# Prologue of an audio block: constants in two parts, attention over two more PSUM banks, the first fetched rows later

### What is the reference?

```python
scores = einsum('bnf,fo->bn', x, score_proj)
_, top_idx = top_k(scores, 375)                       # L0_tok
h = take(x, top_idx) * sigmoid(take(scores, top_idx))
q, k, v = split(layernorm(h) @ qkv_w + qkv_b)         # 8 heads of 8
a = softmax(q * scale @ k.T + rpb_table[rel_idx])
h = h + (a @ v) @ proj_w + proj_b
y = layernorm(h)                                      # L0_ffn, 8 heads of 64
# product keys: 2 x 64 sub-keys of 32 a head, the best 16 of each, then the best 16 sums
w = softmax(final_scores); ind = final_indices + head * 4096
k = sum(w * keys_table[ind]);  v = sum(w * values_table[ind])
h = h + causal_attention(y @ Wq, k, v) @ Wo
```

### What was edited?

Three parts, all ahead of the first dense slot. (1) Eleven constants are written first; the others follow GpSimd's first score product, and TensorE, VectorE and ScalarE no longer wait for all of them. The transposes of the sub-keys, their copies and the scaling of the query weights move behind the scores and ranks. (2) In the prologue the attention scores and the transposes of the weights alternate between two banks each, the value products have two banks of their own, and two waits on TensorE are left out. (3) The 32 fetches leave the prologue; the first batch's dense stage takes all 96, from slot 0 instead of 6 on, beside the next batch's first 32.

```diff
-def select_steps():
+def select_steps(deep=False):
+    back = 2 if deep else 1
...
-                s += [("T", ("qk", g, n), (.4, .4, .16)[n % NT] + (.65 if n > 1 else 0.), *((("p", g, n - 1), ("pt_lo", g, n - 2)) if n else (("k", g),)))]
+                free = [("k", g)] if n < back else [("p", g, n - 1)] * (not deep) + [("pt_lo", g, n - 2)]
+                s += [("T", ("qk", g, n), (.4, .4, .16)[n % NT] + (.65 if n > 1 else 0.), *free)]
             if n:
-                s += [("T", ("pt", g, n - 1), .33, ("p", g, n - 1), ("pt_lo", g, n - 2))]
+                s += [("T", ("pt", g, n - 1), .33, ("p", g, n - 1), ("pt_lo", g, n - 1 - back))]
...
 def lanes_of(kind):
 
     lanes = [("combo", n // NC, combo_steps(n), max(8 * n - 14, 0), 8 * n - 4) for n in range(1, NC + (kind != "last"))]
-    lanes += [("fetch", 0, FETCH_LATE, *FETCH_SLOTS[0])]
+    lanes += [("fetch", 0, FETCH, 0, FETCH_SLOTS[0][1]) if kind == "first" else ("fetch", 0, FETCH_LATE, *FETCH_SLOTS[0])]
...
 def prologue_order():
 
-    lanes = [("front", 0, FRONT), ("top", 0, topk_steps(0)), ("front", 1, front_part(0)), ("front", 1, front_part(1)), ("fetch", 0, FETCH_EARLY)]
+    deep = select_steps(deep=True)
+    lanes = [("front", 0, deep), ("top", 0, topk_steps(0)), ("front", 1, front_part(0)), ("front", 1, deep[PARTS[1]:PARTS[2]])]
...
+        def in_prologue(b, gr):
+
+            return b == 0 or (b == 1 and gr == 0)
+
+        def qk_bank(b, gr, n):
+            return s_bank[0] if in_prologue(b, gr) and n % 2 else fa
+
+        def pt_bank(b, gr, n):
+            return s_bank[1] if in_prologue(b, gr) and n % 2 else fb
+
+        def pv_banks(b, gr):
+            return (kv_bank, s_bank[2]) if in_prologue(b, gr) else fa2
...
+        N_WEIGHTS = 16 * 16
+        N_FIRST = 16 * 2
...
             load_x(0)
+            sp.dma_start(w_score[:, :], score_proj.rearrange("f o -> (o f)").partition_broadcast(TP)).then_inc(first_loaded, 16)
+            sp.dma_start(rel_tab[:, :], rpb).then_inc(first_loaded, 16)
             s = weights_loaded
-            sp.dma_start(w_score[:, :], score_proj.rearrange("f o -> (o f)").partition_broadcast(TP)).then_inc(s, 16)
-            sp.dma_start(rel_tab[:, :], rpb).then_inc(s, 16)
...
-            for m in (ident, ident16, identb, flip, causal, sel):
+            for m in (ident, flip):
                 made(g.memset(m[:], 0.0))
+            made(g.affine_select(out=ident[:, :], in_=ident[:, :], compare_op=ALU.not_equal, fill=1.0, base=0,
+                                 pattern=[[-1, 128]], channel_multiplier=1))
+            made(g.affine_select(out=flip[:, :], in_=flip[:, :], compare_op=ALU.not_equal, fill=1.0, base=-126,
+                                 pattern=[[1, 127]], channel_multiplier=1))
+            made(g.memset(ext[:, 0:123], 0.0))
             made(g.memset(ties[:, 0:6 * TP], -TIE))
             made(g.memset(ties[:, 6 * TP:], 0.0))
+            tri = ties[:, 5 * TP:6 * TP]
+            made(g.affine_select(out=tri, in_=tri, compare_op=ALU.is_gt, fill=0.0, base=0,
+                                 pattern=[[-1, TP]], channel_multiplier=1))
             made(g.memset(half[:, :], -0.5))
             made(g.memset(shift[:, :], -SHIFT))
             made(g.memset(xnT[64:65, :], 1.0))
-            made(g.memset(ext[:, 0:123], 0.0))
-            for m in (ident, ident16, identb):
-                made(g.affine_select(out=m[:, :], in_=m[:, :], compare_op=ALU.not_equal, fill=1.0, base=0,
...
+            def later_constants():
+                made(g.iota(ranks_row[:, :], [[1, PICKED]], base=0, channel_multiplier=0, allow_small_or_imprecise_dtypes=True))
+                for m in (ident16, identb, causal, sel):
+                    made(g.memset(m[:], 0.0))
...
             def score_mul(b):
-                if isinstance(b, int) and b == 0:
-                    pool.wait_ge(weights_loaded, N_WEIGHTS)
+                if b == 0:
+                    pool.wait_ge(first_loaded, N_FIRST)
                 after(pool, "front", "T", "pick", NT - 1, b=b - 1)
                 pool.wait_ge(x_loaded, b * 16 + 16)
                 g.tensor_tensor(xw[:, :, :], xin[:, :, :], w_score[:, :].unsqueeze(1).broadcast_to([TP, XT, DIM]), ALU.mult).then_inc(fG, 1)
+                if b == 0:
+                    later_constants()
...
@@ -758,6 +784,8 @@
                 after_alone(pool, "front", "V", "ranks", b=b)
                 if t == 0:
                     after_alone(pool, "front", "T", "pv_end", 1, b=b - 1)
+                if b == t == 0:
+                    pool.wait_ge(const_pe, 2)
                 g.tensor_scalar(hot[:, t, :], ranks_row[:, :], rank[:, t:t + 1], None, ALU.is_equal).then_inc(fG, 1)
...
-            pe.wait_ge(weights_loaded, N_WEIGHTS)
-            pe.wait_ge(const_pool, CONSTS)
-            mm(fa[0:HEADS, 0:127], rel_tab[:, :], flip[:, :], start=True, stop=True).then_inc(const_pe, 1)
-            for q in range(2):
-                for gr in range(2):
-                    last = tr(fb[:, (q * 2 + gr) * 64:(q * 2 + gr) * 64 + 64], attn[0:64, q * 256 + gr * 128:q * 256 + gr * 128 + 128], ident[0:64, 0:64])
-            last.then_inc(const_pe, 1)
-            pe.wait_ge(const_dve, 2)
-            pe.wait_ge(const_act, 1)
-            pe.wait_ge(heads_scaled, 6)
+            pe.wait_ge(first_loaded, N_FIRST)
+            pe.wait_ge(const_pool, FIRST_CONSTS)
+            mm(s_bank[0][0:HEADS, 0:127], rel_tab[:, :], flip[:, :], start=True, stop=True).then_inc(const_pe, 1)
+
+            def transposed_keys():
+                pe.wait_ge(weights_loaded, N_WEIGHTS)
+                for q in range(2):
+                    for gr in range(2):
+                        last = tr(s_bank[2][:, (q * 2 + gr) * 64:(q * 2 + gr) * 64 + 64], attn[0:64, q * 256 + gr * 128:q * 256 + gr * 128 + 128], ident[0:64, 0:64])
+                last.then_inc(const_pe, 1)
...
                 pe.wait_ge(*reached("front", "V", "score", b=b))
@@ -844,6 +872,8 @@
                 for t in range(XT):
                     last = tr(fa2[t // 3][0:TP, t % 3 * TP:t % 3 * TP + TP], score[:, t:t + 1].broadcast_to([TP, TP]), ident[0:TP, 0:TP])
                 last.then_inc(fT, 1)
+                if b == 0:
+                    transposed_keys()
...
             def qk_proj(which, bank):
                 def f(b, gr):
                     if which == 0:
+                        if b == gr == 0:
+                            pe.wait_ge(heads_scaled, 6)
                         if gr == 0:
                             pe.wait_ge(*reached("front", "V", "v_lo", b=b))
...
-            def pv(gr, n):
+            def pv(b, gr, n):
 
                 hh, it = n // NT, n % NT
                 at = 384 + it * 32 + hh % 2 * 2 * DH
-                o = fa2[hh // 2][0:TP, at:at + 2 * DH]
+                o = pv_banks(b, gr)[hh // 2][0:TP, at:at + 2 * DH]
...
-                else:
+                elif not in_prologue(b, gr):
                     pe.wait_ge(*reached("front", "A", "p", gr, n - 1, b=b))
                 if n >= 2:
                     pe.wait_ge(*reached("front", "V", "pt_lo", gr, n - 2, b=b))
-                    pv(gr, n - 2)
+                    pv(b, gr, n - 2)
+                bank = qk_bank(b, gr, n)
                 k0 = 32 * hh
                 if b == gr == n == 0:
                     pe.wait_ge(hankel_loaded, 16 * HEADS)
-                last = mm(fa[0:TP, 0:PICKED], qT[k0:k0 + 3 * DH, it * TP:it * TP + TP], kT[k0:k0 + 3 * DH, :], start=True, stop=True)
+                    pe.wait_ge(const_dve, 2)
+                    pe.wait_ge(const_act, 1)
+                last = mm(bank[0:TP, 0:PICKED], qT[k0:k0 + 3 * DH, it * TP:it * TP + TP], kT[k0:k0 + 3 * DH, :], start=True, stop=True)
...
-                else:
+                elif not in_prologue(b, gr):
                     pe.wait_ge(*reached("front", "V", "pt_lo", gr, n - 1, b=b))
                 for jt in range(NT):
-                    last = tr(fb[0:TP, jt * TP:jt * TP + TP], prob[:, n % 2, jt * TP:jt * TP + TP], ident[0:TP, 0:TP])
+                    last = tr(pt_bank(b, gr, n)[0:TP, jt * TP:jt * TP + TP], prob[:, n % 2, jt * TP:jt * TP + TP], ident[0:TP, 0:TP])
...
+                if b == n == 0:
+                    pe.wait_ge(const_pool, CONSTS)
...
-            act.wait_ge(const_pe, 2)
-            act.wait_ge(zeroed, 2)
...
-            last.then_inc(const_act, 1)
-            act.wait_ge(const_pool, CONSTS)
+            act.wait_ge(const_pool, FIRST_CONSTS)
+
+            def spread_keys():
+                act.wait_ge(const_pe, 2)
+                act.wait_ge(zeroed, 2)
...
+                            last = nc.scalar.activation(w_keys[32 * hh:32 * hh + 32, q * 2 + gr, hh, :], s_bank[2][32 * hh:32 * hh + 32, at:at + 64], ACT.Copy)
+                last.then_inc(const_act, 1)
 
             def eneg(b):
                 act.wait_ge(*reached("front", "V", "score", b=b))
                 after(act, "front", "V", "den", b=b - 1)
```

(123 more changed lines are left out.)

### Where does the old version spend its time?

One profiled execution on the slowest core, in us unless ns is written; L12 is line 12 of the kernel. 1 busy time (PEld: TensorE's weight loads), 2 busy tenths in 40 slices (PEclk: granted clock), 3 DMA queues, 4 the chain that ended last, 5 costly groups with the idle time before them and its releaser, 6 DMA issues.

```text
span 4614.5 us, 74147 instructions
## 1 busy us (share of the span) xinstructions
PE 4271.4 (93%) x21782; PEld 2683.8 (58%) x21782; DVE 3953.2 (86%) x15818; ACT 3211.5 (70%) x8049; POOL 2556.0 (55%) x2788
## 2 busy tenths in 40 slices
PE   4548999999999999999999999999999999999998
PEld 3335665656566565656656565665656566565555
DVE  2458899999999999999999989999999999989874
ACT  1136777767777776767777677777767777777765
POOL 2255646566564656656465655647566564755660
PEclk9769999999999999999999999999999999999998
DMA  5010101111010111101011110101011010101110
GB/s 123 4 26 21 28 21 29 24 26 28 22 28 21 29 24 25 28 22 28 21 29 24 26 28 23 28 21 30 23 26 28 23 27 21 28 22 25 30 29 2
DMA packets 148697, 123.16 MB, mean 27 GB/s; under 512 B 114246, under 2 KB 122054, under 8 KB 148294
## 3 DMA queue, kind: packets, MB, share of 16 engines
q0 software_dynamic: 122880, 100.09, 9.2%
q1 hardware_dynamic: 25414, 18.33, 1.9%
HBM read 114.59 MB, written 1.54 MB: 25 GB/s over the span
## 4 chain that ended last, share of the span: by engine, by line
PE 68%; DVE 18%; POOL 5%; ACT 5%; issue 3%; DMA 2%; ACTq 0%; POOLq 0%; DVEq 0%
PE bank L982 32%; PE bank L988 8%; PE bank L1040 5%; DVE weight L1582 4%; POOL picked_rows L811 4%; DVE norms L1277 3%; PE bank L918 2%; PE bank L904 2%; PE bank L1057 2%; DMA picked_rows<-in_kv_table_dram,row_index 2%; PE bank L852 2%; PE bank L1041 1%; DVE attn L1345 1%; ACT weight L1177 1%; ACT picked_rows L1085 1%
## 5 line engine op out<-in xcount | busy, mean ns | idle before, releaser
L982 PE MATMUL bank<-weight,table 128*128 128x375 f32 x6144 | 2495.9, 489 | 98.9 <-DVE weight L1582 90.9
L1177 ACT ACTIVATE weight<-bank,shift 128x375 f32<-128x375 f32 x3072 | 1750.2, 574 | 759.7 <-PE bank L988 745.3
L811 POOL DMA_INDIRECT picked_rows<-in_kv_table_dram,row_index x1536 | 1880.5, 1224 | 620.4 <-issue 408.6
L1582 DVE SCALAR_TENSOR_TENSOR weight<-bank,weight 128x375 f32<-128x375 f32 x3072 | 1659.1, 543 | 286.0 <-ACT weight L1177 246.0
L982 PEld LDWEIGHTS bank<-weight,table 128*128 128x128 f32 x6144 | 1073.8, 193 | 501.7 <-DVE weight L1582 298.3
L988 PE MATMUL bank<-halves,sel 128*128 128x375 f16 x3072 | 1005.5, 327 | 34.5 <-ACT halves L1085 34.5
L1085 ACT ACTIVATE picked_rows<-picked_rows,wkn 125x128 f32<-125x128 f32 x1536 | 528.1, 399 | 66.9 <-DMA picked_rows<-in_kv_table_dram,row_index 65.1
L988 PEld LDWEIGHTS bank<-halves,sel 128*128 128x128 f16 x3072 | 320.2, 104 | 295.5 <-issue 75.1
L776 POOL TENSOR_TENSOR cand<-top 125x68 f32<-125x68 f32 (+6 forms) x672 | 162.7, 263 | 385.1 <-DVE top L1417 339.8
L788 POOL TENSOR_TENSOR sims<-sims,off 125x384 f32<-125x384 f32 x96 | 82.2, 856 | 528.7 <-DVE off L1468 528.7
L1085 ACT ACTIVATE attn<-bank 125x375 f16<-125x375 f32 (+1 forms) x448 | 217.6, 486 | 162.2 <-PE bank L918 126.2
(11 more groups left out here) (192 smaller groups left out, 6437.7 us busy)
## 6 DMA issues: line engine op xcount, KB each, us to landing
picked_rows<-in_kv_table_dram,row_index POOLq DMA_INDIRECT x1536, 3.4
table<-in_kv_table_dram SPq DMA_DIRECT2D x48, 256.0 KB, 18.0
xin<-in_x_dram SPq DMA_DIRECT2D x16, 187.5 KB
out_dram<-result SPq DMA_DIRECT2D x16, 93.8 KB
hankel<-kvT SPq DMA_DIRECT2D x8, 61.5 KB
w_pk<-in_L_ffn_Wq_pk_dram SPq DMA_DIRECT2D x1, 128.0 KB
w_q<-in_L_ffn_Wq_dram SPq DMA_DIRECT2D x1, 128.0 KB
w_o<-in_L_ffn_Wo_dram SPq DMA_DIRECT2D x1, 128.0 KB
```

The costliest lines, as they stand in the source:

```text
L811: g.indirect_dma_start(out=picked_rows[:, k, :], out_offset=None, in_=kv_table[:, :], in_offset=bass.IndirectOffsetOnAxis(ap=row_index[:, ...
L982: mm(kv_bank[:, 0:PICKED], t, weight[:, u % 4, :], start=(tile == 0), stop=(tile == PER_HEAD - 1)).then_inc(pair_sums, 1)
L1177: nc.scalar.activation(weight[:, u % 4, :], score_bank(u)[:, 0:PICKED], ACT.Exp, bias=shift[:, :]).then_inc(pair_exps, 1)
L1582: V.scalar_tensor_tensor(out=weight[:, u % 4, :], in0=score_bank(u)[:, 0:PICKED], scalar=0.0, in1=weight[:, u % 4, :], op0=ALU.is_ge, op1= ...
```

### How fast was the old version?

| what | before |
|---|---|
| time, median of 3 | 4614.48 us (4613.48 to 4618.74) |
| profiled execution: time, span | 4616.23 us, 4614.5 us |
| PE / DVE / ACT / POOL busy, share of the span | 93% / 86% / 70% / 55% |
| first dense product (L982) in the chain of waits | 315.80 us |
| fetches (L811) from 264 to 316 us | 30 |
| PE busy, 1000 to 1300 us, and 4000 to 4300 us | 291.58 us, 293.50 us |
| PE busy, 400 to 500 us (first dense stage) | 41.98 + 43.94 us |
| one fetch (L811) on POOL; one scaling (L1085) on ACT | 1224 ns; 399 ns |
| start of a fetch to the next in the prologue | 276.17 to 277.70 us |

### What was predicted before the run?

It took one dependent chain to bound the prologue and TensorE, 97 to 99% busy, the rest. 12 + 1 + 36.5 - 6 = 43 us took 4614.5 to about 4571 us, between 4557 and 4588, 0.93 faster.

### What happened to the run time?

New time over old: 0.9945, so faster.

| | before | after |
|---|---|---|
| median | 4614.73 us (4 runs, 4613.48 to 4618.74) | 4589.37 us (4 runs, 4588.04 to 4590.06) |
| ratio | 1 | 0.9945, 95% interval 0.9933 to 0.9957 |
| span of the profiled execution | 4614.5 us | 4588.3 us |
| first dense product in the chain of waits | 315.80 us (L982) | 261.99 us (L1019) |

The account below looks back on a forecast made before the run.

Parts of the forecast that it names:

- the prediction's three gains: Prologue: constants split about 12 us, attention banks 1 us, 32 fetches moved out 36.5 us; together 49.5 us.
- There is room: First batch's dense stage: 128 fetches, about 195 us of GpSimd in about 267, and 13 us more ScalarE scalings would fit.
- uneven waits: First batch's dense stage, with 128 fetches instead of 96: expected to give back some 6 us.
- the way to a slower kernel: First dense stage: in-order ScalarE waits for late rows, stopping exponentials; over 49 us back, about 4625 us; chance of slower 0.04.
- Its opening: Before the first dense sum one dependent chain counts, by when links start; after it TensorE is 97 to 99% busy.
- The constants: Prologue start: scores and ranks run while GpSimd fills the rest; one-hot work at about 24.5 instead of 36.90, about 12 us.
- The banks: Prologue attention: almost nothing, 1 us, since the value product follows VectorE's remainder and the exponential only ties.
- The fetches on the prologue's path: Prologue end: moving the first 32 fetches and scalings removes 34 us, plus about 2.5 us of interruptions to GpSimd.

### Why was the prediction right in sign and too hopeful in size?

**The main cause: one stop of 21.4 us, not foreseen.** The first dense product came 53.8 us earlier, where the prediction's three gains made 49.5; what failed lies behind it. With all 96 fetches of the first batch in its dense stage, beside the next batch's first 32, the last 16 came at the very end of GpSimd's queue for that stage. They were issued from 531.43 us on, one every 1.5 us, up to 554.64, and the last landed at 558.01. Their index had been ready at 489.4; before the change, the last of the same 16 went 11 us ahead of the stage's last dense step instead of 16 us behind it. ScalarE, which works its queue in order, stood at their scalings, and the copies that TensorE needed stood behind these: two neighbouring dense steps started 23.7 us apart, where 2.3 us lay between them before. With the scalings alone moved into the next stage and the fetches left where they were, the gap was 0.8 us. That settles what made the stop. It does not make all of it a gain: that kernel took 4580.88 us, and one with the whole unit (fetches, scalings, sums) moved took 4576.03, against 4589.37 for the change. So 8 to 13 us came back, and the rest went again in the second stage, which then carried the work.

**"There is room", the step that failed.** The prediction put 128 fetches, about 195 us of GpSimd, against a stage of 267 us and gave 6 us back for uneven waits. Measured from the start of the dense steps, the lead of the changed kernel over the one before fell from 54.0 to 22.8 us by the stop's end: 31.2 us went back, not 6. Most of GpSimd's idle time was no room: in the first stage before, 52.0 us of it were waits for VectorE's search in the middle of its queue, and 49.9 us of such waits were still there after, with 46 us more work around them (its other waits shrank from 36.7 to 16.6). A sum of idle time says what would fit if the order were free. Here the order is fixed, a fetch whose index is ready stands behind a search step that still waits, and there are buffers for the rows of only 16 fetches. The prediction did name the right mechanism, ScalarE waiting for late rows, but only as the way to a slower kernel, at over 49 us; at 21 us it belonged to the likely case. Besides the stop, 9.8 us went earlier in the stage (lead 54.0 to 44.2). With the late unit moved whole 4.3 us went there, and with the 32 fetches back in the prologue 1.9; what makes up the rest is not shown.

The Trainium skill, PSUM — Partial Sum Buffer, section "Engine vs sequencer instructions", says that the queues of ScalarE, VectorE and GpSimd are strictly first in, first out. This case's trace agrees: ScalarE waited 17.1 us for two landings and TensorE 19.3 us for a copy behind them.

**Two smaller points of the forecast.** Its terms add up to 43.5 us, which it writes as 43. Its opening, that TensorE is 97 to 99% busy after the prologue, does not hold for the first stage, where the profile before already had 85.92 us of 100 (400 to 500 us).

**The constants: right.** About 12 us were forecast; the one-hot work starts 12.9 us sooner (24.00 against 36.90), behind GpSimd's own queue, as said. TensorE's transposes and ScalarE's copies of the keys left the chain. No run puts the constants back alone; what the prologue gained beyond the other two parts is 13.0 us (53.8 - 35.4 - 5.4).

**The banks: right in mechanism for the steady steps, too small in size.** The prediction counted 1 us, because the value product of a step waits for VectorE's remainder (the low part of the weights) whatever the banks. That still holds after: the remainder ends at 62.92, the product starts at 62.98, and three steps take 11.0 us against 11.2. What it left out is the first step of each group of heads. There no transpose stands ahead, and the exponential is on the path. Chain of waits before, then after:

```profile
65.71 0.67 ACT attn L1135 x2
66.43 0.57 PE bank L904
67.00 0.51 PE bank L908 x2
67.51 0.85 PE bank L918 x3
```

```profile
52.93 0.67 ACT attn L1176 x2
53.65 1.00 PE bank L953 x3
```

Before, the second step's scores (L904, L908) had to wait for the exponential to leave their bank, and the transpose (L918) came behind them; after, it follows the exponential at once, 1.1 us sooner. With the smaller gains per step that is about 1.6 us for each of the three groups. With the banks undone the dense sums start 5.4 us later and the time is 4596.98 us, against 4589.37.

**The fetches on the prologue's path: right.** 36.5 us were forecast; with the 32 fetches put back the first dense step comes 35.4 us later. With them back the kernel takes 4598.28 us, so of those 35.4 us only 8.9 were kept.

### What carries over to other kernels?

When work is moved off a prologue into a full stage, find where it lands in each in-order queue and what stands behind it there, not only whether the engine has idle time. Idle time in which a queue waits in its middle for another engine was hardly any room here (52.0 us of it before, 49.9 after). Look first at the last steps of the stage: here 16 fetches that ended 16 us behind the last dense step stopped everything that stood behind their scalings on ScalarE.

### What was not expected of the hardware?

With the stop the granted clock fell too: 1.00 from 530 to 540 us, 0.68 in the next 10, 0.50 from 550 to 560, when TensorE did nothing, and 0.62 in the 10 after. The first two dense products after the stop took 1.59 us together, where two took 0.79 at 533.72 us. Hardly any of this reached the time: the lead was 22.8 us at the first step after the stop and 22.7 eight steps later. A shorter shortage did it as well: with the scalings moved, 2.23 us of TensorE work in a window of 5 us was followed by windows at 0.60 and 0.50.
